# Reordering the vector, scalar and load work of a tile in the last stage of a fused attention and int8 layer

## The diff under test

It acts in five places.

- The epsilon of a norm is no longer added by a DVE instruction into `c_ve`; ACT takes the root of the variance with epsilon as the bias of its instruction. This holds for all norms, those of the first stage too.
- On DVE, a tile's round is now: norm of O, first residual, F part 0, norm of x1, F parts 1 and 2, scale of the quantization, F part 3, norm of F's output of tile j-2, quantized values of tile j, last residual of tile j-2. Before, the quantized values of tile j and the norm and residual of the finished tile stood at the head of the next round, before the norm of O.
- ACT's round follows the same order: O's norm, x1's norm, quantization, last norm.
- At the turn from attention to the last stage the last inversion on DVE goes ahead of the scale and the values of tile 0's quantization. The loads of x, y, the scales and the bias, and the first transpose, are issued in another order.
- The buffers `x1_1` and `x1_3` change places.

Left out below are the lists of semaphore names, from which `ve_a`, `mv_c` and `ve_c` go.

```diff
...
@@ -299,7 +299,6 @@
         bqk = at("bqk", [128, 2 * H], F32, small + 1536)
         bn6 = at("bn6", [128, 4, 6], F32, small + 1664)
         mv = at("mv", [128, 2], F32, small + 1760)
-        c_ve = at("c_ve", [128, 1], F32, small + 1792)
         c_sd = at("c_sd", [128, 1], F32, small + 1824)
         c_rs = at("c_rs", [128, 4], F32, small + 1856)
         c_nm = at("c_nm", [128, 4], F32, small + 1888)
@@ -343,8 +342,8 @@
         even = PLANS[0].NK * 256
         ysb = [at("ysb%d" % p, [128, 512], F32, A + 8 * KB * p + even) for p in range(2)]
 
-        x1 = [at("x1_0", [128, C], F32, A), at("x1_1", [128, C], F32, A + 8 * KB),
-              at("x1_2", [128, C], F32, A + 24 * KB), at("x1_3", [128, C], F32, A + 56 * KB)]
+        x1 = [at("x1_0", [128, C], F32, A), at("x1_1", [128, C], F32, A + 56 * KB),
+              at("x1_2", [128, C], F32, A + 24 * KB), at("x1_3", [128, C], F32, A + 8 * KB)]
         wrk = at("wrk", [128, C], F32, A + 16 * KB)
         yj = at("yj", [128, 2, H, 128], BF16, A + 32 * KB)
         bohl = at("bohl", [128, C], BF16, A + 40 * KB)
@@ -504,6 +503,11 @@
                     if h == H - 1 and c == NC - 1:
                         load_xc(0)
                         load_y(2)
+                        w.wait_ge("pv_mm", H * N)
+                        w.wait_ge("den_mm", H * pl.NB)
+                        load_xc(1)
+                        w.wait_ge("ln2", 1)
+                        sp.dma_start(out=wsc[:, :], in_=wsc_b).then_inc(S["cw_in"], 16)
                     w.wait_ge("y_ev", n + 1)
                     sp.dma_start(
                         out=yt_h[a - pl.q0:a - pl.q0 + m, :, h, :].rearrange("t d q -> d t q"),
@@ -512,27 +516,22 @@
                     if h == H - 1 and c == 0:
                         load_y(0)
                         load_y(1)
-            w.wait_ge("pv_mm", H * N)
-            load_xc(1)
+            transpose(0)
             for i in range(4):
                 w.wait_ge("ys%d" % i, 16 * len(range(i, H * NC, 4)))
             load_xc(2)
-            w.wait_ge("den_mm", H * pl.NB)
+            load_y(3)
+            w.wait_ge("ln2", 2)
+            sp.dma_start(out=fb[:, :], in_=fbias_b).then_inc(S["cf_in"], 16)
             load_xc(3)
-            w.wait_ge("ln2", 1)
-            sp.dma_start(out=wsc[:, :], in_=wsc_b).then_inc(S["cw_in"], 16)
-            for j in range(1, NQ):
+            for j in range(2, NQ):
                 if j + 2 < NQ:
                     load_y(j + 2)
                 transpose(j - 1)
-                if j == 1:
-                    w.wait_ge("ln2", 2)
-                    sp.dma_start(out=fb[:, :], in_=fbias_b).then_inc(S["cf_in"], 16)
                 if j == NQ - 1:
                     transpose(j)
-                if j >= 2:
-                    store_out(sp, w, j - 2)
-                if 2 <= j < NQ - 2:
+                store_out(sp, w, j - 2)
+                if j + 2 < NQ:
                     load_xc(j + 2)
             store_out(sp, w, NQ - 2)
             for n in range(4):
@@ -890,10 +889,10 @@
             w = Seen(a, S)
             NK, NQ, NC, N = pl.NK, pl.NQ, pl.NC, pl.N
             for t in range(NK):
-                w.wait_ge("ve_a", t + 1)
+                w.wait_ge("ag_a", t + 1)
                 if t >= 1:
                     w.wait_ge("rs_a", t)
-                a.activation(c_sd[:, :], c_ve[:, :], AF.Sqrt).then_inc(S["sd_a"], 1)
+                a.activation(c_sd[:, :], mv[:, 1:2], AF.Sqrt, bias=eps[:, :]).then_inc(S["sd_a"], 1)
                 w.wait_ge("nm_a", t + 1)
                 if t >= 2:
                     w.wait_ge("tp_mm", 2 * (t - 1))
@@ -935,10 +934,10 @@
                 if pl.copy_due(s):
                     copy_values(*pl.copy_due(s))
             def deviation(i):
-                w.wait_ge("ve_c", i + 1)
+                w.wait_ge("ag_c", i + 1)
                 if i >= 1:
                     w.wait_ge("rs_c", i)
-                a.activation(c_sd[:, :], c_ve[:, :], AF.Sqrt).then_inc(S["sd_c"], 1)
+                a.activation(c_sd[:, :], mv[:, 1:2], AF.Sqrt, bias=eps[:, :]).then_inc(S["sd_c"], 1)
 
             def quantize(j):
                 w.wait_ge("rc_ok", j + 1)
@@ -954,34 +953,33 @@
                              scale=c_rs[:, i % 4:i % 4 + 1]).then_inc(S["ln4"], 1)
 
             i = 0
-            for j in range(NQ + 2):
-                if 1 <= j <= NQ:
-                    quantize(j - 1)
-                if j >= 3:
-                    last_norm(j - 3, i)
+            for j in range(NQ):
+                deviation(i)
+                w.wait_ge("nm_c", i + 1)
+                if j >= 1:
+                    w.wait_ge("qn_ok", j)
+                src = ob[j][:, :] if j < 2 else ps[:, 0:4, :].rearrange("p a b -> p (a b)")
+                if j < 2:
+                    w.wait_ge("job_ev", pl.kq_end[H - 1] + 4 * j + 4)
+                a.activation(wrk[:, :], src, AF.Identity, bias=c_nm[:, i % 4:i % 4 + 1],
+                             scale=c_rs[:, i % 4:i % 4 + 1]).then_inc(S["ln2"], 1)
+                if j == 0:
+                    for s in range(H * N, H * N + LAG + 1):
+                        if pl.copy_due(s):
+                            copy_values(*pl.copy_due(s))
+                deviation(i + 1)
+                w.wait_ge("nm_c", i + 2)
+                w.wait_ge("x1_ok", j + 1)
+                a.activation(wrk[:, :], x1[j % 4][:, :], AF.Identity,
+                             bias=c_nm[:, (i + 1) % 4:(i + 1) % 4 + 1],
+                             scale=c_rs[:, (i + 1) % 4:(i + 1) % 4 + 1]).then_inc(S["ln3"], 1)
+                quantize(j)
+                i += 2
+                if j >= 2:
+                    last_norm(j - 2, i)
                     i += 1
-                if j < NQ:
-                    deviation(i)
-                    w.wait_ge("nm_c", i + 1)
-                    if j >= 1:
-                        w.wait_ge("qn_ok", j)
-                    src = ob[j][:, :] if j < 2 else ps[:, 0:4, :].rearrange("p a b -> p (a b)")
-                    if j < 2:
-                        w.wait_ge("job_ev", pl.kq_end[H - 1] + 4 * j + 4)
-                    a.activation(wrk[:, :], src, AF.Identity, bias=c_nm[:, i % 4:i % 4 + 1],
-                                 scale=c_rs[:, i % 4:i % 4 + 1]).then_inc(S["ln2"], 1)
-                    if j == 0:
-                        for s in range(H * N, H * N + LAG + 1):
-                            if pl.copy_due(s):
-                                copy_values(*pl.copy_due(s))
-                    i += 1
-                    deviation(i)
-                    w.wait_ge("nm_c", i + 1)
-                    w.wait_ge("x1_ok", j + 1)
-                    a.activation(wrk[:, :], x1[j % 4][:, :], AF.Identity,
-                                 bias=c_nm[:, i % 4:i % 4 + 1],
-                                 scale=c_rs[:, i % 4:i % 4 + 1]).then_inc(S["ln3"], 1)
-                    i += 1
+            last_norm(NQ - 2, i)
+            i += 1
             deviation(i)
             w.wait_ge("nm_c", i + 1)
             for n in range(4):
@@ -1000,6 +998,7 @@
             v.memset(sel4[:, :], 0.0)
             v.memset(half[:, :], 0.5)
             v.memset(rnd[:, :], ROUND)
+            v.memset(eps[:, :], LN_EPS)
             v.memset(c127[:, :], 127.0).then_inc(S["bo_a"], 1)
             w.wait_ge("bo_a", 1)
             v.reciprocal(r127[:, :], c127[:, :]).then_inc(S["bo_a"], 1)
@@ -1015,12 +1014,9 @@
             stats = {"a": 0, "c": 0}
 
             def norm_end(parts, i, tag):
-                v.bn_aggr(mv[:, :], parts[:, :, :]).then_inc(S["ag_" + tag], 1)
-                w.wait_ge("ag_" + tag, i + 1)
                 if i >= 1:
                     w.wait_ge("sd_" + tag, i)
-                v.tensor_scalar(c_ve[:, :], mv[:, 1:2], LN_EPS, None, ALU.add
-                                ).then_inc(S["ve_" + tag], 1)
+                v.bn_aggr(mv[:, :], parts[:, :, :]).then_inc(S["ag_" + tag], 1)
                 w.wait_ge("sd_" + tag, i + 1)
                 b = i % 4
                 v.reciprocal(c_rs[:, b:b + 1], c_sd[:, :]).then_inc(S["rs_" + tag], 1)
@@ -1283,10 +1279,10 @@
             o_out(6)
             second_norm(0, 1)
             o_out(7)
+            invert(*last, 0)
             quant_scale(0)
-            invert(*last, 0)
+            invert(*last, 1)
             quant_out(0)
-            invert(*last, 1)
             w.wait_ge("y_ev", H * NC)
             w.wait_ge("exp_ok", H * N)
             w.wait_ge("pv_mm", H * N)
@@ -1300,35 +1296,30 @@
             quant_scale(1)
             i = 4
             for j in range(2, NQ):
-                quant_out(j - 1)
-                if j >= 3:
-                    last_norm(j - 3, i)
-                    last_residual(j - 3)
-                    i += 1
                 w.wait_ge("nm_c", i)
                 norm_of(ps[:, 0:4, :].rearrange("p a b -> p (a b)"), i, "c", ("o_mm", 4 * j + 1))
+                if j == 2:
+                    quant_out(1)
```

(30 more changed lines are left out.)

## What the kernel has to compute

```python
def reference(x, Wq, bq, Wk, bk, Wv, bv, Wo, bo, weight, w_scale, bias):
    # x: 4 x 4096 x 2048 float32, 16 heads of 128, weight: 2048 x 2048 int8
    x = x + LN(attention(LN(x)) @ Wo + bo)      # causal softmax attention
    h = LN(x)
    scale = max(absmax(h, axis=-1), 1e-7) / 127
    q = clip(round(h / scale), -128, 127).astype(int8)   # per token
    f = (q @ weight.T) * scale * w_scale + bias
    return x + LN(f.astype(float16))
# LN(x) = (x - mean) / sqrt(var + 1e-5) over the last axis
```

## The kernel as it stood

| what | value |
|---|---|
| time, median of 3 runs | 2281.61 us (2279.97 to 2284.14) |
| the profiled execution | 2282.92 us, span 2281.3 us on core 2 |
| spans of the even cores 0, 2, 4, 6 | 2266.5, 2281.3, 2267.1, 2270.8 us |
| spans of the odd cores 1, 3, 5, 7 | 2208.8, 2200.1, 2210.7, 2207.5 us |
| mean granted TensorE clock, cores 0 to 7 | 0.986, 0.986, 0.974, 0.987, 0.984, 0.984, 0.977, 0.986 |
| busy on core 2: PE, DVE, ACT, POOL | 93%, 61%, 44%, 11% |
| largest PE groups of the last stage: F (L883), O (L867) | 297.9 us, 286.7 us |

### Profiler output for the unedited kernel

One profiled execution on the slowest core, in us unless ns is written; L12 is line 12 of the kernel. 1 busy time (PEld: TensorE's weight loads), 2 busy tenths in 40 slices (PEclk: granted clock), 3 DMA queues, 4 the chain that ended last, 5 costly groups with the idle time before them and its releaser, 6 DMA issues.

```text
span 2281.3 us, 35443 instructions; the slowest of 8 cores (2200.1 to 2281.3 us)
## 1 busy us (share of the span) xinstructions
PE 2114.4 (93%) x11037; PEld 979.2 (43%) x11252; DVE 1393.0 (61%) x2486; ACT 995.4 (44%) x1437; POOL 247.1 (11%) x444
## 2 busy tenths in 40 slices
PE   4799999999999999999999999997889999999995
PEld 2454444444444444444444444443334444444442
DVE  4552321566666676667766666676566666666666
ACT  4550000556555555565556555655423232322322
POOL 0000100011011101110111011103011111111112
PEclk9899999999999999999999999999999999999997
DMA  8643321121121012101210121084143333333332
GB/s 222 192 146 85 60 63 39 31 42 25 24 42 40 15 36 41 40 16 35 42 40 11 40 41 40 13 167 176 59 152 93 97 97 111 111 111 107 91 84 80
DMA packets 167393, 168.68 MB, mean 74 GB/s; under 512 B 135842, under 2 KB 146594, under 8 KB 158498
## 3 DMA queue, kind: packets, MB, share of 16 engines
q1 hardware_dynamic: 157412, 124.38, 18.6%
q0 software_dynamic: 9792, 41.95, 9.1%
HBM read 140.61 MB, written 44.04 MB: 81 GB/s over the span
## 4 chain that ended last, share of the span: by engine, by line
PE 56%; DVE 19%; issue 11%; ACT 9%; DMA 3%; DVEq 1%; POOL 0%; ACTq 0%; SPq 0%; POOLq 0%
PE ps L708 21%; PE ps L695 12%; PE ps L743 8%; PE ps L760 7%; DVE bn L1035 7%; PE ps L774 3%; DVE rb L1139 2%; DVE d_am L1214 2%; ACT wrk L981 2%; ACT wrk L945 2%; ACT fo L952 2%; ACT wrk L971 2%; DVE rb L1137 1%; DMA wv<-wv_p 1%; PE ps L802 1%
## 5 line engine op out<-in xcount | busy, mean ns | idle before, releaser
L933 ACT ACTIVATE P<-ps,negb 128x512 bf16<-128x512 f32 (+2 forms) x1104 | 677.9, 617 | 494.9 <-PE ps L743 483.4
L708 PE MATMUL ps<-xT,wqk 128*128 128x384 bf16 (+1 forms) x2996 | 740.1, 354 | 3.5
L708 PEld LDWEIGHTS ps<-xT,wqk 128*128 128x128 bf16 x3072 | 297.6, 98 | 261.6 <-issue 5.4
L743 PE MATMUL ps<-kq 128*128 128x512 bf16 (+2 forms) x1086 | 377.9, 348 | 11.2 <-ACT P L933 9.4
L760 PE MATMUL ps<-P,v_sb 128*128 128x512 bf16 (+3 forms) x1073 | 368.9, 346 | 15.3 <-DVE P L1117 12.9
L883 PE MATMUL ps<-xT,qx 128*128 128x512 bf16 x1317 | 297.9, 384 | 16.1 <-DMA qx<-qn 14.7
L695 PE MATMUL ps<-wv,xT 128*128 128x512 bf16 x1312 | 302.0, 389 | 9.0 <-DMA wv<-wv_p 7.2
L867 PE MATMUL ps<-xT,yj 128*128 128x512 bf16 x1191 | 286.7, 393 | 1.5 <-issue 0.2
L883 PEld LDWEIGHTS ps<-xT,qx 128*128 128x128 bf16 x1344 | 132.7, 99 | 178.3 <-issue 23.8
L695 PEld LDWEIGHTS ps<-wv,xT 128*128 128x128 bf16 x1344 | 133.1, 100 | 169.1 <-issue 22.1
L1070 DVE TENSOR_SCALAR kq<-ps,bqk 128x384 bf16<-128x384 f32 (+1 forms) x192 | 131.0, 683 | 104.3 <-PE ps L708 103.0
(11 more groups left out here) (91 smaller groups left out, 1632.3 us busy)
## 6 DMA issues: line engine op xcount, KB each, us to landing
xin<-x_seq SPq DMA_DIRECT2D x21, 1024.0 KB, 6.3
x<-x_seq SPq DMA_DIRECT2D x21, 1024.0 KB, 5.7
out<-x SPq DMA_DIRECT2D x20, 1024.0 KB, 3.8
v_g<-vst SPq DMA_DIRECT2D x84, 128.0 KB, 1.7
v_sb<-v_g SPq DMA_DIRECT2D x16, 672.0 KB, 4.7
yj<-yt_h SPq DMA_DIRECT2D x21, 512.0 KB, 6.9
wv<-wv_p POOLq DMA_DIRECT2D x16, 512.0 KB, 10.0
wqk<-wq_p POOLq DMA_DIRECT2D x16, 512.0 KB, 5.2
```

The costliest lines, as they stand in the source:

```text
L708: mm = pe.matmul(ps[:, JOB + job % 2, 0:n * 128], wqk[p][:, 0 if kind == "q" else 1, kc, :], xt_cols(pl, a, n, kc), start=(kc == 0), stop= ...
L743: pe.matmul(ps[:, S_BANK + s % 2, q0 * 128:n * 128], k_cols(pl, h, kt, 1), q_cols(pl, h, a + q0, n - q0), start=True, stop=True).then_inc( ...
L933: a.activation(P[:, s % RP, q0 * 128:m], ps[:, S_BANK + s % 2, q0 * 128:m], AF.Exp, bias=negb[:, k:k + 1], scale=SCALE).then_inc(S["exp_ok ...
```

## Forecast, written ahead of the run

The DVE-ACT chain was taken to bound the last stage: 30.65 us a tile, falling to 27.0 us, under TensorE's 28.5 us. Gains of 38, 14 and 4 us make 56 us, less 3 us: 2228 us, 8 in 10 between 2218 and 2250 us.

## Timing with the edit

New time over old: 0.9733, so faster.

| | before | after |
|---|---|---|
| median time | 2281.23 us (4 runs) | 2221.26 us (4 runs, lowest 2219.18 us) |
| ratio after / before, 95% interval | | 0.9733, 0.9717 to 0.9750 |
| span of the profiled execution, slowest core | 2281.3 us, core 2 | 2217.4 us, core 0 |
| spans of the even cores 0, 2, 4, 6 | 2266.5, 2281.3, 2267.1, 2270.8 us | 2217.4, 2214.9, 2211.5, 2210.4 us |
| busy: PE, DVE, ACT | 93%, 61%, 44% | 94%, 62%, 45% |

Some executions of either kernel have a low granted clock on one die and take longer, among them the run of the changed kernel at 2489.96 us; all ratios and the medians of the experiments leave them out (the changed kernel's median is then 2220.7 us, of four), and the last experiment is read on a core of the other die.

The account below looks back on a forecast made before the run.

Parts of the forecast that it names:

- DVE's wait before it writes the quantized values: Last stage, DVE before `qn`: 2.3 us idle per tile, to be filled by F's last part and the last norm's statistics.
- the one before the last residual: Last stage, DVE: 43.0 us idle over 20 tiles, half to be filled by `qn`, 1.2 us off a tile's time.
- the three norms of a round: Last stage: each norm loses a DVE instruction of 0.15 us and its handover, about 0.8 us together.
- The turn: Passage from attention to last stage: tile 2's norm of O ahead of tile 1's `qn`, x earlier; about 4 us gained.
- the rounds: Last stage, tile after tile: 2.1 us gained on each of 18 tiles, 38 us in all.
- nothing else gates O: Last stage: ACT's norm of O ends well inside the following F, so no other wait holds O; TensorE sets 28.5 us.
- The end: After the last O: waits and slow runs of the last two F and DVE's backlog go, about 14 us gained.
- the last F's wait for its transpose and its slow run: End of the kernel: 3.64 us of waiting and 16.68 us of running against 13.98 us; 6.3 us gained.
- DVE's backlog: End of the kernel: work DVE still has after the last F, 3 us gained.
- The rival: Last stage: unbroken TensorE work lowers the granted clock, tile time 31.9 us, about 2287 us; chance of slower 0.04.
- The 3 us taken off for clock and handovers: Whole kernel: 3 us subtracted from the summed gain of 56 us for clock and handovers.

Follow-up runs that it names:

- the last experiment: The kernel before with only the new list of loads and the new places of `x1_1` and `x1_3`, old order and epsilon: 2276.3 us, ratio 0.9993.

## Review

### Why the prediction was right

The main cause is the order of the work on DVE and ACT in a tile's round. With that order put into the old kernel alone, the time went from 2279 us, as the old kernel ran beside it, to 2232 us (ratio 0.9801, interval 0.9777 to 0.9825), and the stretch from the start of O (the output product) of tile 3 to the end of the last O, 17 rounds and one O, went from 530.3 to 499.0 us, the same as with the whole change. The new list of loads adds 10 to 12 us, but only on top of the order; epsilon as ACT's bias adds about 1 us there, which the medians alone cannot tell from nothing.

**A chain bounded the stage, not an engine.** The prediction read this from two O starts 30.65 us apart, both released by ACT, against 28.5 us of matmuls. Two cores of the old kernel confirm it: on core 0 O waits 1.98 us in nearly every round and runs at full speed, on core 2 waits of 1.98 and 0.30 us mostly take turns and the O behind the longer one runs at a granted clock of 0.90, and yet nearly every round is 30.63 us long on both. TensorE's round is now 28.49 us, and DVE's, where it is not held up, 27.23 us; forecast were 28.5 and 27.0 us.

The Trainium skill's page "Perfetto Trace Analysis", section "Identifying the Most-Contended Engine", has one work first on the engine with the highest occupancy. For TensorE it would not go by the busy share of matmuls alone, but neither DVE nor ACT comes near: TensorE was 93% busy over the span, they 61% and 44%. Its work was not touched; what was rearranged belonged to the other two. The section "Optimization Strategy" of the same page of the Trainium skill, which has one look for gaps on that engine and for what blocks it, is what fits this trace.

**Work put into waits is what made the round short.** DVE's wait before it writes the quantized values went from 47.8 to 0.0 us over 21 tiles, the one before the last residual from 43.0 to 22.1 us over 20. The strongest single proof is the swap of two neighbours: with the quantized values ahead of the last norm again, no work added, the round of DVE was 30.13 us, O waited for ACT again, and the kernel took 2263.5 us in place of 2220.7 us.

**Epsilon was priced too high, and it hardly mattered.** The prediction gave the three norms of a round 0.8 us. With epsilon moved to ACT in the old kernel alone, the round fell from 30.65 to 30.13 us, 0.5 us; with 0.5 in place of 0.8 us the forecast of DVE's round would have been 27.3 us, against 27.23 us measured. What it missed is that the root itself gets longer, from 203 to 294 ns. The Trainium skill's page "ScalarE: Activation LUTs", section "What ACT_TABLE_LOAD costs", says that each 128x1 pointer operand adds about 93 ns to such an instruction; the trace agrees with 91 ns. On the old kernel epsilon was worth about 10 us (ratio 0.9958), on the changed one 0.9 us of the medians, with overlapping intervals, since DVE waits for TensorE there.

**The turn and the rounds were mis-sized against each other.** The prediction gave the rounds 38 us and the turn 4 us. Measured by TensorE, the rounds gained 31.3 us and the turn 12.9 us; the sum, 44 us, is close to the forecast 42 us. The step that failed was to count at the turn only what the chain of DVE and ACT gained. In the old kernel the first F (the int8 layer's product) waited 8.43 us for a transpose issued behind three tiles of x, and took 15.55 us at a granted clock of 0.89. Rows of core 2: the first F and the O behind it from the timeline, and from the chain that ended last ACT's norm that releases that O's banks:
```profile
1665.85 15.55 PE L883 MATMUL ps<-xT,qx 128*128 128x512 bf16 x63 [8.43 <-DMA qx<-qn]
1681.24 0.38 PE L864 MATMUL ps<-bohl,sel 128*128 128x512 bf16 x1
...
1672.92 2.07 ACT wrk L971
```
So O of tile 3 started at 1681.2 us, although ACT had released its banks at 1675.0 us. TensorE was 6 us behind the chain and ran its first rounds at 28.49 us until it had caught up, so these 6 us are part of what I had booked under the rounds at 2.1 us each. The old kernel with only the new list of loads shows the exchange: the turn got 7.7 us shorter, the rounds 6.0 us longer, and the time did not change measurably. The sum came out because the chain, and not the first F, set the old kernel's time: on core 2 the chain of work that ended last goes from 1635 us to the end over DVE, ACT, GpSimd and one load of x, and over no matmul. What the prediction did not see is that the late transpose would have counted once the chain was short: its "nothing else gates O" holds only with the new list of loads. With the new order and the old list the kernel took 2232 us, and the first F waited 9.23 us.

**The end was right in size, by luck, and wrong in its path.** Forecast 14 us, measured 12.6 us. The prediction counted 6.3 us for the last F's wait for its transpose and its slow run, nearly as much for the F before it, and 3 us for DVE's backlog. The waits of F did go, and the last three F ran as one piece of 41.60 us. But they had not set the end: in the old kernel DVE finished the statistics of the last O 12.1 us after that O, and from there on it waited for no F. In the changed kernel it finished them after 1.0 us. This backlog is 11.1 of the 12.6 us, where the prediction gave it 3 us; the waits of F, given about 11 us, were another sign of the same lag. That both ways come to nearly the same number is chance.

**Clock.** The rival, that an unbroken TensorE would be granted less clock, did not come true: the granted clock of the slowest core was 1.00 from 1700 to 2140 us (0.98 on the slowest core before), and the gaps between rounds, some of which had slow matmuls behind them, are gone. The 3 us taken off for clock and handovers were not lost.

The forecast of 2228 us was 7 us above the 2221 us measured, on a change of 60 us. About 1 us from the stretches (44 against 42 us for turn and rounds, less 1 us at the end) and the 3 us of reserve account for 4 us of it. The other 3 us are not explained; the old kernel's own median differed by as much between groups of runs (2277.4, 2279.0 and 2281.2 us).

### What to carry to other kernels

When two in-order engines hand a tile to and fro, add up one full round of the chain and compare it with the busiest engine's round; if the chain is longer, look in each engine's list for a wait that has independent work standing right behind it, and swap the two. Once the chain is shorter than the busy engine's round, stop: shortening it by another 0.5 us a round bought about 1 us of 2221 us here, at the turn and at the end. At the end, look at how far the helper engines are behind the last tile, and not at the waits of the busy engine, which may lie beside the path. At a change of stage, issue first the transfer that the next matmul waits for; but an earlier start counts only if the chain behind it is not the limit.

### What the runs showed that I had not expected

A transpose's cost was in its place in the queue. In the changed kernel with the old list of loads it was issued right behind three tiles of x, the scales and a y; it occupied its issuing queue for 11.08 us and the first F waited 8.98 us. With the new list one tile of x and the scales had gone out 19 us earlier and the rest came behind it; it took 1.70 us to issue, as in this timeline of the changed kernel, and the F waited for nothing:
```profile
1638.59 1.70 SPq L451 DMA_TRANSPOSE qx<-qn  x1
1640.56 0.34 SPq L439 DMA_DIRECT2D x<-x_seq  x1
```
A lag of the helper engines is paid once more at the end. With the two DVE neighbours swapped (the quantized values ahead of the last norm) the rounds lost 1.64 us each or a little more, 29.7 us in all, and the end another 13.3 us, which the excess of a round does not show. Of these, 10.7 us are backlog that had been hidden behind TensorE's work, since DVE finished with the last O 11.7 us after it in place of 1.0 us, and 2.6 us lie in the longer chain behind it.

Not every gap brought slow matmuls. On core 2 of the old kernel the O after 2.33 us of idle time took 16.36 us in place of 14.67 us (granted clock 0.90). In the old kernel with only the new list of loads, core 0 ran one O behind a gap of 1.98 us at a granted clock of 0.88, and other O behind gaps of 1.98 and 2.27 us at 1.00. What decides this between such gaps stays open. While the chain set the pace a slow O cost nothing, since the next wait was shorter by as much.
